# Attention over latent keys: the projection of a later group and the context transposes move from a group's second step to its first

### Which function is being tuned?

```python
def ffn(x):                                   # one feed-forward block
    g = (x @ gate_w.T) * gate_s
    u = (x @ up_w.T) * up_s
    return ((silu(g) * u) @ down_w.T) * down_s

def attention(h):                             # 16 heads, latent keys and values of 64
    q_nope, q_pe = split(h @ q_w.T)           # per head 128 and 64
    kv_lat, k_pe = split(h @ kv_down_w.T)     # 64 and 64
    k_nope, v = split(layernorm(kv_lat, ln_g, ln_b) @ kv_up_w.T)
    query = concat(q_nope, rope(q_pe))
    key = concat(k_nope, rope(k_pe))          # k_pe is shared by the heads
    return (softmax(query @ key.T / sqrt(192)) @ v) @ out_w.T

x = x + 0.5 * ffn(layernorm(x))
x = x + attention(layernorm(x))
x = x + 0.5 * ffn(layernorm(x))               # x: 4 x 1024 x 256, float32
```

### What was edited?

TensorE projects the queries of group n + 3 and transposes the context of group n - 2 in step 0 of group n, ahead of the context product of that step; before, the context transposes followed that product, and the projection closed step 1, behind the transpose of the maxima. In group 0 the projection stays in step 1, now ahead of that transpose. ScalarE's copy of the projection moves from behind tile 3's exponential (and the copy of the context and the shift) to ahead of tile 2's. VectorE takes the context's low part ahead of the p_lo tile 7 of the previous group, and rotates right behind that tile, ahead of the second maximum. No instruction is added or taken away, and no buffer changes.

```diff
--- before.py
+++ after.py
@@ -1119,13 +1119,15 @@
                         output_weights_high(act, 3)
                     if n >= 2:
                         context_out(n - 2)
+                    if n and n + LEAD_Q < NG:
+                        latent_queries(n + LEAD_Q)
                     exps(n, 2)
                     exps(n, 3)
                     if n:
                         context_copy(n - 1)
                     if n + 1 < NG:
                         maxima_out(n + 1)
-                    if n + LEAD_Q < NG:
+                    if n == 0:
                         latent_queries(n + LEAD_Q)
                     for kt in range(4, KT):
                         exps(n, kt)
@@ -1419,17 +1421,17 @@
                     ahead = n + LEAD_M < NG
                     if ahead:
                         maxima(n + LEAD_M, 0)
-                    probabilities(n - 1, 7)
                     if n >= 2:
                         context_out(n - 2)
+                    probabilities(n - 1, 7)
+                    if n + LEAD_Q < NG:
+                        rotate(n + LEAD_Q)
                     if ahead:
                         maxima(n + LEAD_M, 1)
                     if by_vector(n, 1):
                         probabilities(n, 1)
                     if n + 1 < NG:
                         maxima_out(n + 1)
-                    if n + LEAD_Q < NG:
-                        rotate(n + LEAD_Q)
                     if ahead:
                         maxima(n + LEAD_M, 2)
                     probabilities(n, 3)
@@ -1716,17 +1718,16 @@
                             maxima(LEAD_M, p)
                         elif n + LEAD_M < NG:
                             maxima(n + LEAD_M, p)
+                        if p == 0 and n >= 2:
+                            context_out(n - 2)
+                        if p == (1 if n == 0 else 0) and n + LEAD_Q < NG:
+                            project(n + LEAD_Q)
                         if p >= LAG_P:
                             context(n, p - LAG_P)
                         elif n:
                             context(n - 1, p - LAG_P + KT // 2)
-                        if p == 0 and n >= 2:
-                            context_out(n - 2)
-                        if p == 1:
-                            if n + 1 < NG:
-                                maxima_out(n + 1)
-                            if n + LEAD_Q < NG:
-                                project(n + LEAD_Q)
+                        if p == 1 and n + 1 < NG:
+                            maxima_out(n + 1)
                         if p == 2 and n:
                             context_sum(n - 1)
                             if n >= 2:
```

### What did one profiled run look like?

How to read it: one execution, slowest core, us unless ns; L and a number is a source line. 1 busy time by engine, 2 the same in 40 slices (tenths; PEclk the granted TensorE clock), 3 DMA queues, 4 the chain that set the end, 5 groups by cost and what they waited for, 6 DMA issues and landing times.

```text
span 354.7 us, 5649 instructions; the slowest of 8 cores (348.8 to 354.7 us)
## 1 busy us (share of the span) xinstructions
PE 326.9 (92%) x1860; PEld 260.4 (73%) x1860; DVE 269.4 (76%) x439; ACT 231.8 (65%) x423; POOL 212.3 (60%) x192
## 2 busy tenths in 40 slices
PE   5879796999879999999999999999999899999997
PEld 5857785888637676776776777867767577778986
DVE  3398779468896877978879779779788797885632
ACT  2636432252448988878879788788788688876432
POOL 3326416466637967858659668677596486543513
PEclk9699899899989999999999999999999999999999
DMA  6999100000000000000000000000000000000000
GB/s 111 310 316 339 66 2 0 12 5 1 3 0 2 0 0 3 0 0 2 15 2 2 0 2 1 1 2 0 0 2 2 2 0 0 2 1 2 0 31 31
DMA packets 5340, 11.30 MB, mean 32 GB/s; under 512 B 640, under 2 KB 4288, under 8 KB 4672
## 3 DMA queue, kind: packets, MB, share of 16 engines
q1 hardware_dynamic: 4608, 10.36, 9.1%
q10 hardware_dynamic: 704, 0.60, 1.2%
HBM read 10.36 MB, written 0.52 MB: 31 GB/s over the span
## 4 chain that ended last, share of the span: by engine, by line
PE 49%; DVE 30%; issue 6%; POOL 5%; ACT 4%; DMA 4%; SPq 1%; DVEq 0%; POOLq 0%; ACTq 0%
DVE mx L1313 9%; PE s_pair L1568 8%; PE pair L1495 6%; DVE rotated L1243 5%; PE pre_bank L1518 5%; PE pair L1597 4%; PE pair L1585 4%; DMA kvu<-in_kvu 4%; PE pair L579 3%; PE bank L595 3%; DVE q_sb L1243 3%; POOL odd_lows L833 2%; PE pre_bank L579 2%; PE pre_bank L668 2%; DVE xn L449 2%
## 5 line engine op out<-in xcount | busy, mean ns | idle before, releaser
L1067 ACT ACTIVATE prob<-s_pair,raise_p 128x512 f32<-128x512 f32 x128 | 88.0, 689 | 30.4 <-PE s_pair L1568 22.6
L1313 DVE TENSOR_REDUCE mx<-pre_bank 128x1 f32<-128x1024 f32 x58 | 70.6, 1217 | 6.7 <-PE pre_bank L1518 6.2
L1079 ACT ACTIVATE p_hi<-prob 128x512 fp32r<-128x512 f32 x120 | 75.5, 629 | 0.0
L833 POOL TENSOR_TENSOR odd_lows<-prob,p_hi 128x512 f16<-128x512 f32 x46 | 66.8, 1467 | 14.5 <-ACT p_hi L1079 13.5
L833 POOL TENSOR_TENSOR even_lows<-prob,p_hi 128x512 f16<-128x512 f32 x46 | 66.0, 1447 | 13.3 <-ACT p_hi L1079 11.4
L1568 PE MATMUL s_pair<-q_hi,kst_lo 128*128 128x512 f32 x128 | 51.9, 406 | 0.5 <-issue 0.3
L1568 PE MATMUL s_pair<-q_hi,kst_hi 128*128 128x512 f32 x128 | 50.1, 392 | 0.0
L1568 PE MATMUL s_pair<-q_lo,kst_hi 128*128 128x512 f32 x128 | 50.1, 392 | 0.0
L927 POOL TENSOR_TENSOR q_sb<-q_sb,rotated 64x512 f32<-64x512 f32 x16 | 20.6, 1287 | 42.6 <-DVE rotated L1243 42.5
L1518 PE MATMUL pre_bank<-kst_hi,q_hi 128*128 128x512 f32 x116 | 38.1, 410 | 7.9 <-DVE mx L1313 7.9
L1585 PE MATMUL pair<-p_hi,vst 128*128 128x512 f32 x128 | 39.8, 392 | 0.0
(11 more groups left out here) (243 smaller groups left out, 803.0 us busy)
## 6 DMA issues: line engine op xcount, KB each, us to landing
qn_raw<-in_qn SPq DMA_DIRECT2D x2, 1024.0 KB, 15.0
ow_raw<-in_ow SPq DMA_DIRECT2D x1, 2048.0 KB, 16.2
kvu<-in_kvu SPq DMA_DIRECT2D x1, 1024.0 KB, 13.6
qp_raw<-in_qp SPq DMA_DIRECT2D x1, 1024.0 KB, 13.4
dn_raw<-in_dn SPq DMA_DIRECT2D x1, 640.0 KB, 17.2
gu_raw<-in_gu SPq DMA_DIRECT2D x2, 256.0 KB, 7.8
gu_raw<-in_gu SPq DMA_DIRECT2D x1, 512.0 KB, 10.6
x<-in_x SPq DMA_DIRECT2D x1, 512.0 KB, 16.2
```

Source lines behind the costliest of these rows:

```text
L833: vec.tensor_tensor(p_lo[n % 2][:, kt, :], prob[:, kt % PROB_BUFS, :], f32(p_hi[:, kt % SPLIT_BUFS, :]), ALU.subtract).then_inc(done, 1)
L1067: nc.scalar.activation(prob[:, kt % PROB_BUFS, :], S_BANK[kt % 2], ACT.Exp, bias=raise_p[:, :], scale=SCALE).then_inc(at.e, 1)
L1079: nc.scalar.activation(p_hi[:, kt % SPLIT_BUFS, :], prob[:, kt % PROB_BUFS, :], ACT.Copy).then_inc(at.phi, 1)
L1313: nc.vector.reduce_max(mx[n % 2][:, b:b + 1], maxima_bank(n, b), AX).then_inc(at.mx, 1)
```

### How long did it take before?

| | |
|---|---|
| time, median of 3 runs | 356.64 us (356.02 to 359.05) |
| time of the profiled execution | 356.61 us |
| span of its slowest core | 354.7 us (cores 348.8 to 354.7) |
| mean granted TensorE clock of that core | 0.976 |
| busy: TensorE (PE) | 326.9 us, 92% |
| busy: VectorE (DVE) | 269.4 us, 76% |
| busy: ScalarE (ACT) | 231.8 us, 65% |
| busy: GpSimd (POOL) | 212.3 us, 60% |

### Faster or slower?

The edit saved 0.8% of the run time.

The changed kernel took 353.55 us (median of 4, 353.17 to 353.62) against 357.06 us for the kernel before in the same comparison (median of 4, 356.02 to 359.05). These medians are 3.5 us apart, but the four times of the kernel before spread over 3 us. The ratio is 0.992 (95% interval 0.9897 to 0.9942), which is 2.9 us, and the two profiled executions are 2.99 us apart. The prediction said 351.6 us, 5.0 us less than before. It gave a gain of over 1% the chance 0.64; the result lies within 1%, which had 0.29.

A forecast was written before the change was run, and what follows sets the result against it. TensorE was taken to bound the sixteen-group loop. 12 groups x 0.44 us = 5.3 us, less 0.3 us for returning waits, gave 356.64 - 5.0 = 351.6 us, between 349.8 and 355.8 us in 8 of 10 cases.

The forecast's parts named there:

- TensorE stands once per group, 0.44 us: First step of each group: TensorE wants pre_bank before VectorE has read the last maxima out; 0.44 us of a 13.97 us period.
- an earlier projection lets the rotation go ahead of it: Third maximum starts when its product is there; up to 1.0 us of lead should make the 0.44 us wait vanish.
- 12 equal groups of 0.44 us: Gain over the sixteen-group loop: 5.3 us, less 0.3 us for short waits coming back in the second step.
- the last groups, which have no projection, keep their time: End of the loop: without a projection, these groups were forecast to take as long as before.
- a context product that waits behind ScalarE: First two steps: VectorE's row behind ScalarE stalls TensorE 1.0 us in twelve groups, 363.4 us; slower by over 1%: 0.07.
- the swap on VectorE and the earlier context transposes as nothing or as a risk: First two steps: no gain credited to either; context's low part, p_lo tile and rotation in a row might make TensorE wait.

### Why was the prediction right, and where its steps missed?

The prediction put the gain where the steady groups gave it. It read that TensorE stands once per group, 0.44 us, for the tile `pre_bank` that VectorE has not yet reduced; that this goes back to VectorE rotating the projected queries while the third maxima product lies ready; and that an earlier projection lets the rotation go ahead of it. The period fell from 13.97 to 13.45 us, 0.5 us per group, and in the changed kernel these groups hold no stop of TensorE for VectorE. With VectorE's rotation alone put back in its old place the period was 14.02 us, with a stop of 0.64 us, and the kernel took 358.63 us (more than the kernel before, as the loss in the late groups told below stayed). This is the main cause of the measured gain: the rotation left the stretch between the third product and the third maximum.

The size fits less well than the cause. Forecast were 5.0 us, and the kernel gained 2.9 us by the ratio of the runs. The 5.0 us stand in the loop's first nine intervals, but partly by luck: nine and not twelve gave them, and the first gave twice its share. With 0.3 us from the three behind them and 2.4 us lost at the loop's end, that makes the 2.9 us.

Three steps missed.

First, the sum took 12 equal groups of 0.44 us. An interval here is the time from one group's transposes that sum the context to the next group's. The first nine gave 5.0 us: 1.1 us in the first one, where TensorE has no output product yet (0.71 us) and had stood 0.81 us for VectorE, and about 0.5 us in each of the others. The three intervals with the normalisation for the last block, where 3 x 0.5 = 1.5 us was to be expected, gave 0.34 us. In the changed kernel VectorE has extra work there and comes to its low tile behind GpSimd instead of ahead of it, and TensorE stands 1.23 us twice for the fourth maximum. Here one of the two, in the timelines of the changed kernel's VectorE, GpSimd and TensorE:

```profile
250.03 1.81 DVE L833 TENSOR_TENSOR even_lows<-prob,p_hi 128x512 f16<-128x512 f32 x1
251.76 0.68 DVE L1358 TENSOR_REDUCE ctx_tok<-bank 128x256 f32<-128x512 f32 x1
...
252.68 1.37 DVE L1363 TENSOR_TENSOR ctx_tok<-ctx_tok,rec 128x256 f32<-128x256 f32 x1
```

```profile
249.99 1.30 POOL L833 TENSOR_TENSOR even_lows<-prob,p_hi 128x512 f16<-128x512 f32 x1 [0.71 <-POOL q_sb L927]
```

```profile
255.34 0.71 PE L1520 MATMUL pre_bank<-kst_hi,q_hi 128*128 128x512 f32 x2 [1.23 <-DVE mx L1315]
```

VectorE's tile begins 0.04 us after GpSimd's and takes 1.81 us. The kernel before had its own long stop among these three intervals, which the changed kernel has not:

```profile
275.60 0.73 PE L1518 MATMUL pre_bank<-kst_hi,q_hi 128*128 128x512 f32 x2 [1.61 <-DVE mx L1313]
```

So TensorE stood for VectorE 1.61 us once and 0.44 us three times before, 2.93 us together, and 2.46 us after. This was read from the traces; no run took the normalisation away.

Second, the prediction said that the last groups, which have no projection, keep their time. They lost 2.43 us. Without a projection nothing is won in them, but the swap on VectorE (the context's low part ahead of p_lo tile 7) still acts: VectorE waits for ScalarE's high part of the context while a tile lies ready that TensorE's context product needs. The changed kernel's VectorE, then TensorE, in group 14:

```profile
298.60 0.42 DVE L1369 TENSOR_TENSOR cT_lo<-bank,cT_hi 128x256 fp32r<-128x256 f32 x1 [1.78 <-ACT cT_hi L1091]
298.94 1.26 DVE L833 TENSOR_TENSOR odd_lows<-prob,p_hi 128x512 f16<-128x512 f32 x1
```

```profile
300.35 1.02 PE L1599 MATMUL pair<-odd_lows,vst 128*64 128x512 f16 x7 [1.09 <-DVE odd_lows L833]
```

In group 15 it is the high part of tile 7, which VectorE makes there as well, and 0.97 us. With tile 7 taken first in these two groups only, and all else as changed, the kernel took 350.98 us and their intervals fell from 12.03 and 12.64 us to 10.87 and 11.34; with the swap alone put into the kernel before, it took 359.52 us and they rose from 10.87 and 11.37 us to 12.01 and 12.65. Both give the late groups' 2.4 us to that order. The prediction had named this danger, a context product that waits behind ScalarE, but for all groups, with 1.0 us each, and not for the ones where it came.

Third, the prediction gave the gain to the projection's earlier place and counted the swap on VectorE and the earlier context transposes as nothing or as a risk. In truth the projection with its copy and rotation, moved alone, gained nothing (356.02 us against 356.27 us before). With the early transposes added but tile 7 still first it took 355.3 us, 0.3% less than the kernel before beside it, and with the swap added but the transposes late 366.87 us, 2.9% more. Of the kernels that ran, only those with all of it together run the steady groups without a stop. By their rows the reason is how close the second maximum comes: in the changed kernel it ends 7.41 us after the group's first maxima product where TensorE wants the tile at 7.51 us. With tile 7 first, that tile starts 0.3 us sooner, meets GpSimd's subtraction, takes 1.50 us instead of 1.16, and the second maximum ends at 7.75 us. And with the transposes behind the projection, VectorE's first instruction of the swapped order waits 1.30 us, and the second maximum ends at 7.70 us.

Which engine comes first also accounts for most of VectorE's 5 us more and GpSimd's 8 us less of busy time. When subtractions of both engines meet, the later one is stretched. VectorE's low part of the queries (L839) and the subtraction on GpSimd (L833) beside it, first in the kernel before, then in the changed kernel:

```profile
203.58 0.68 DVE L839 TENSOR_TENSOR q_lo<-q_sb,q_hi 128x512 fp32r<-128x512 f32 x1
203.63 1.77 POOL L833 TENSOR_TENSOR even_lows<-prob,p_hi 128x512 f16<-128x512 f32 x1
```

```profile
199.78 1.29 POOL L833 TENSOR_TENSOR even_lows<-prob,p_hi 128x512 f16<-128x512 f32 x1
200.09 1.53 DVE L839 TENSOR_TENSOR q_lo<-q_sb,q_hi 128x512 fp32r<-128x512 f32 x1 [0.49 <-ACT q_hi L1031]
```

In one steady group VectorE is busy 12.07 instead of 11.71 us and GpSimd 9.40 instead of 10.02 us. Busy time moves from one engine to the other, and it costs nothing while VectorE has time there, which in the steady groups it does. The Trainium skill, "SBUF — State Buffer", section "SBUF: two separate sides", says that VectorE and GpSimd share a pair of ports as an exclusive lock: an instruction of VectorE with two SBUF inputs and one of GpSimd that reads SBUF do not run side by side, and the one that starts first holds the other off. The traces agree: VectorE's subtraction took 0.68 us where it began ahead of GpSimd's (changed kernel) and 1.68 us where it began 0.16 us behind (the kernel with the transposes late), and the reductions and rotations out of PSUM keep 1.23 and 0.69 us beside GpSimd's.

### What carries over to other kernels?

When a change moves an instruction in a pipeline of in-order engines, look at the groups at the end of the loop on their own: there the part that pays may be absent and the part that was its price still acts (here 2.4 of the 5.4 us won in the loop, had back by one condition on the group number). A wait of one engine is put down to the last instruction before it, but the thing to move stands some instructions earlier, where an input lay ready and was not read. And before moving one part of a change alone, compare each engine's margin with the few tenths of a microsecond by which two engines' instructions miss each other; a part that is worthless alone may be what makes another work.

### What was not expected of the hardware?

Whether VectorE's or GpSimd's subtraction begins first is decided by hundredths of a microsecond and is worth about a microsecond. The same low tile on VectorE took 0.68 us when it began 0.08 us ahead of GpSimd's (209.53 against 209.61 us in the changed kernel, where GpSimd's then took 1.75 instead of 1.29 us), and 1.81 us when it began 0.04 us behind. Between these the extra time shrinks as GpSimd's lead grows: 1.68, 1.53 and 1.16 us for leads of 0.16, 0.31 and 0.68 us. Lead and extra time add up to 1.16 or 1.17 us in all four, and a tile that began 1.27 us behind took 0.68 us again:

```profile
243.98 0.68 DVE L833 TENSOR_TENSOR odd_lows<-prob,p_hi 128x512 f16<-128x512 f32 x1
```

In the two kernels with tile 7 first and the projection early, the groups come in a pattern: two of 13.80 us and one of 14.60 to 14.67 us. So a kernel whose instructions are all fixed need not have one steady period. No run took GpSimd's subtractions out of the way, so the size of this effect is read from rows, not from a run without it.
